# Attention's set-up: fills on GpSimd, first rows loaded beside the weights, first rows normalised on VectorE

**Trace summary.** The page is one execution under the profiler, slowest core; times in us unless marked ns, Lnnn a source line. Parts: engine busy times, 40 slices in busy tenths (PEclk is TensorE's granted clock), DMA queues, the critical chain, the costliest instruction groups (busy, mean ns, idle before and its releaser), DMA issues. The chain is left out here.

```text
span 5193.4 us, 136697 instructions
## 1 busy us (share of the span) xinstructions
PE 4847.4 (93%) x38519; PEld 3622.6 (70%) x38519; DVE 3936.1 (76%) x9088; ACT 3769.2 (73%) x8417; POOL 3416.4 (66%) x6649
## 2 busy tenths in 40 slices
PE   4999999999999999999999999996999999999998
PEld 3677677777677777777777777674777777777776
DVE  4666667766667667676677666675899999999999
ACT  2777777777777777777777677775778788777887
POOL 5455555555555555564565555554899989989998
PEclk9999999999999999999999999998999999999999
DMA  2666676666676676666666666666112112112112
GB/s 75 159 167 160 155 171 157 162 168 153 160 168 160 163 169 162 161 159 161 163 158 163 164 157 157 167 161 177 50 67 68 67 67 72 67 67 69 66 67 68
DMA packets 343448, 681.83 MB, mean 131 GB/s; under 512 B 70188, under 2 KB 109352, under 8 KB 342632
## 3 DMA queue, kind: packets, MB, share of 16 engines
q1 hardware_dynamic: 334832, 670.38, 50.9%
q10 hardware_dynamic: 7800, 2.01, 0.2%
HBM read 174.66 MB, written 108.53 MB: 55 GB/s over the span
## 5 line engine op out<-in xcount | busy, mean ns | idle before, releaser
L684 DVE TENSOR_REDUCE neg_max<-ps_s 128x4 f32<-128x1024 f32 x975 | 1189.6, 1220 | 550.2 <-PE ps_s L385 542.8
L530 ACT ACTIVATE prob<-ps_t 128x1024 f32<-128x1024 f32 x972 | 995.1, 1024 | 491.3 <-PE ps_t L401 485.4
L422 PE MATMUL ps_o<-prob,v_sb 128*32 128x256 f32 x7776 | 1027.9, 385 | 15.9 <-ACT prob L530 15.8
L1291 ACT ACTIVATE scaled<-ps_y,gate 128x128 f32<-128x128 f32 x3072 | 887.0, 388 | 114.6 <-PE ps_y L1233 101.5
L1408 DVE SCALAR_TENSOR_TENSOR part<-ps_y,gate,part 128x128 f32<-128x128 f32 x2304 | 790.1, 343 | 35.7
L401 PE MATMUL ps_t<-st 97*128 97x256 f32 x3888 | 664.5, 293 | 42.7 <-DMA st<-max_rows 42.5
L385 PE MATMUL ps_s<-st 96*128 96x256 f32 x3900 | 663.8, 293 | 30.0 <-DVE neg_max L684 21.1
L422 PE MATMUL ps_r<-prob,ones 128*32 128x256 f32 x5184 | 685.3, 385 | 0.0
L401 PEld LDWEIGHTS ps_t<-st 97*128 97x128 f32 x3888 | 546.1, 190 | 177.5 <-DMA st<-max_rows 82.6
L666 DVE SCALAR_TENSOR_TENSOR nat<-ps_w,qk_bias,nat 128x512 fp32r<-128x512 f32 x492 | 366.6, 745 | 371.3 <-ACT nat L569 371.3
L1233 PE MATMUL ps_y<-e_hi,t_hi 128*128 128x512 f32 x1536 | 555.3, 443 | 90.0 <-DVE part L1408 61.6
(11 more groups left out here) (174 smaller groups left out, 11544.0 us busy)
## 6 DMA issues: line engine op xcount, KB each, us to landing
st<-nat SPq DMA_DIRECT2D x1312, 192.0 KB, 4.0
st<-nat SPq DMA_DIRECT2D x1312, 96.0 KB, 3.3
t_in<-mixed SPq DMA_DIRECT2D x105, 512.0 KB, 3.7
out_dram<-t_out SPq DMA_DIRECT2D x192, 256.0 KB, 2.2
y<-in_x_dram SPq DMA_DIRECT2D x152, 256.0 KB, 2.8
acc<-in_x_dram SPq DMA_DIRECT2D x148, 256.0 KB, 3.1
mixed<-acc SPq DMA_DIRECT2D x111, 256.0 KB, 2.6
mixed<-acc SPq DMA_DIRECT2D x185, 128.0 KB, 2.4
```

The costliest lines, as they stand in the source:

```text
L422: mm = pe.matmul(bank[first:first + HD, cols], left, prob[:, h, half * SEQ:(half + 1) * SEQ], start=(half == 0), stop=(half == 1), tile_po ...
L530: act.activation(prob[:, 2 * pair:2 * pair + 2, :].rearrange("p h s -> p (h s)"), ps_t[:], ACT.Exp, scale=SCALE).then_inc(exp_done, 1)
L684: dve.tensor_reduce(neg_max[:, k % 2, 4 * pair:4 * pair + 4], ps_s[:].rearrange("p (a t) -> p a t", a=4), AX.X, ALU.max, negate=True).then ...
L1291: last = act.activation(scaled[:, p, slot % 2, e - ON_DVE, :], ps_y[y][1][:, (e - ON_DVE) * D:(e - ON_DVE + 1) * D], ACT.Copy, scale=gate[ ...
```

**Timings so far.**

| what | value |
|---|---|
| median of 3 runs | 5196.22 us (5193.24 to 5198.47) |
| the profiled execution | 5195.2 us, span 5193.4 us |
| busy in the span | PE 93%, DVE 76%, ACT 73%, POOL 66% |
| 0 to 25.46 us (set-up), busy | PE 7.18, DVE 18.46, POOL 2.28 us |
| 25.46 to 110 us (lead-in), busy | PE 29.09, DVE 27.86, ACT 27.14, POOL 61.09 us |
| 200 to 1000 us (loop), busy | PE 771.12, DVE 554.64, ACT 575.28, POOL 450.32 us |
| two fills of `acc`, 128 x 2048, GpSimd | 3.55 us, from 25.46 us |
| first small operation of row group 0 on GpSimd | 31.09 us |
| its first pass over the rows | 34.86 us |
| first scores (L385) | 111.55 us |

**Reference program.**

```python
def _ln_c(v, eps=1e-6):                       # along each row of 128
    m = jnp.mean(v, axis=-1, keepdims=True)
    s = jnp.var(v, axis=-1, keepdims=True)
    return (v - m) / jnp.sqrt(s + eps)

x = x + _L0_conv_ref(_ln_c(x), Wq, Wk, Wv, ln_gamma, ln_beta)
# _L0_conv_ref: 9 x 9 overlapping windows of 16 x 16 pixels (step 14) of each image;
# layer norm over the 192 channels of a pixel (times gamma, plus beta), q, k, v,
# softmax attention with 6 heads, windows added back and divided by their count
t = t + _L0_ffn_ref(_ln_t(t), ...)            # 8 experts, the best 2 of each token
```

**Modification.** Three parts. The fills of `st` (now only the half of the row that the keys use) and of the lower part of `acc` go from VectorE to GpSimd in the set-up block, and the fills of `acc` that stood at the head of GpSimd's lead-in go there too. The loads of row groups 0 and 1 are issued in the set-up block, behind the weights; the scaled weights, which lay in `y`, lie in `nat`. In the lead-in (k < 0) VectorE applies the rows' scale, behind that step's row statistics; GpSimd still computes it. TensorE's bias matmuls wait for `w_step` 2 instead of 3.

```diff
-        scaled = y[:, 0, :, :]...
+        spare = nat[:, 0, 0, :, :, :].bitcast(F32)
+        scaled = spare[:, 0, :, :]...
...
 # set-up, sync
+                for q in range(EARLY):                      # EARLY = 2
+                    four_rows(sp, q, 0, q * QROWS * W)
 # set-up, gpsimd
+                pool.wait_ge(const, 9)
+                for i, slot in enumerate(st):
+                    pool.memset(slot[96:97, :, HEADS:2 * HEADS, :].bitcast(F32), 1.0).then_inc(cleared, 1)
+                    pool.wait_ge(cleared, i + 1)
+                pool.memset(acc[LOW:128, 0, 1, :], 0.0).then_inc(cleared, 1)
+                pool.wait_ge(cleared, SLOTS + 1)
+                for n in range(2):
+                    pool.memset(acc[:, 1, n, :], 0.0).then_inc(tail_copied, 1)
 # set-up, tensor
-                pe.wait_ge(w_step, 3)
+                pe.wait_ge(w_step, 2)
 # set-up, vector
-                for slot in st:
-                    dve.memset(slot[96:97, :, :, :].bitcast(F32), 1.0)
-                dve.memset(acc[LOW:128, 0, 1, :], 0.0)
...
 # lead-in, vector
+                def first_rows(group):
+                    rows = y[:, group % 2, :, :]
+                    dve.wait_ge(row_ready, group + 1)
+                    dve.tensor_tensor(rows, rows, row_tmp[:, 3, :].unsqueeze(2).broadcast_to([128, 6, W]), ALU.mult
+                                      ).then_inc(rows_scaled, 1)
+                    dve.wait_ge(rows_scaled, group + 1)
+                    dve.tensor_tensor(rows, rows, row_tmp[:, 4, :].unsqueeze(2).broadcast_to([128, 6, W]), ALU.add
+                                      ).then_inc(y_done, 1)
...
                     for group in groups_beside(k, STATS_AT):
                         row_statistics(turn, group)
+                    if k < 0:
+                        for group in groups_beside(k, ROWS_AT):
+                            first_rows(group)
 # lead-in, gpsimd
-                def normalise_rows(turn, group):
+                def normalise_rows(turn, group, by_dve):
                     n, par = GROUPS_A_TURN * turn + group, group % 2
                     pool.wait_ge(row_counts, n + 1)
                     wait(pool, y_done, n)
...
+                    if by_dve:
+                        return
...
-                        normalise_rows(turn, group)
+                        normalise_rows(turn, group, k < 0)
...
-                for n in range(2):
-                    pool.memset(acc[:, 1, n, :], 0.0).then_inc(tail_copied, 1)
```

More of the change, by code:

```diff
@@ L44 @@
 EDGE = 2 * WIN
+EARLY = 2
 COPIES, SINGLE = 12, 4
@@ L210, in attention, with four_rows @@
         w_slot = y_pix[:, 0, :, :, :].rearrange("p a b c -> p (a b c)").rearrange("p (n q) -> p n q", n=2)
-        scaled = y[:, 0, :, :].rearrange("p r w -> p (r w)").rearrange("p (n q) -> p n q", n=2)
-        scaled_v = y[:, 1, :, :].rearrange("p r w -> p (r w)")[:, 0:2 * C].rearrange("p (n q) -> p n q", n=2)
+        spare = nat[:, 0, 0, :, :, :].bitcast(F32)
+        scaled = spare[:, 0, :, :].rearrange("p c s -> p (c s)").rearrange("p (n q) -> p n q", n=2)
+        scaled_v = spare[:, 1, :, :].rearrange("p c s -> p (c s)")[:, 0:2 * C].rearrange("p (n q) -> p n q", n=2)
         beta_wide = o_sb[:, 0, :, 0:128]
+        y_in = [sem(f"y_in{i}") for i in range(2)]
+        tail_copied = sem("tail_copied")
+        def four_rows(sp, par, b, first):
+            half = QROWS // 2 * W
+            sp.dma_start(y[:, par, 0:4, :].rearrange("p r w -> p (r w)"),
+                         x_hi[b][:, bass.ds(first, QROWS * W)]).then_inc(y_in[par], 16)
+            for i in range(2):
+                sp.dma_start(y[i * LOW:(i + 1) * LOW, par, 4:6, :].rearrange("p r w -> p (r w)"),
+                             x_low[b][:, bass.ds(first + i * half, half)]).then_inc(y_in[par], 16)
         w_in = sem("w_in")
         const = sem("const")
+        cleared = sem("cleared")
         w_turned = sem("w_turned")
@@ L308, in attention @@
         x_in = [sem(f"x_in{p}") for p in range(2)]
-        y_in = [sem(f"y_in{i}") for i in range(2)]
         row_counts = sem("row_counts")
         row_ready = sem("row_ready")
+        rows_scaled = sem("rows_scaled")
         y_done = sem("y_done")
@@ L333, in attention @@
         pool_step = sem("pool_step")
-        tail_copied = sem("tail_copied")
         stored = [sem(f"stored{p}") for p in range(2)]
@@ L767, in load_rows @@
                     b, first = m // NWIN, m % NWIN * (STEP * W) + q * QROWS * W
[L768 to L773, removed]
+                    four_rows(sp, q % 2, b, first)
                 def store_rows(turn, band, chunk):
@@ L814, in window @@
                     for group in groups_beside(k, LOAD_AT):
-                        load_rows(turn, group // QROWS, group % QROWS)
+                        if k >= 0 or group >= EARLY:
+                            load_rows(turn, group // QROWS, group % QROWS)
                     band, w = k // NWIN, k % NWIN
```

**Predicted.** The prediction took a chain of short steps on all engines to bound the start, and TensorE, busy 96%, what follows. Net 11 - 4 = 7 us, slightly less with group 7's rows, led to 5189.5 us, range 5184 to 5195.5.

**Outcome.** The edit hardly moved the run time (-0.23%).

| what | before | after |
|---|---|---|
| median device time, 18 runs each | 5194.7 us (5181.18 to 5201.58) | 5180.5 us (5171.39 to 5190.98) |
| ratio | | 0.9977 (95% interval 0.9969 to 0.9984) |
| profiled execution, its span | 5195.2 us, 5193.4 us | 5189.1 us, 5187.3 us |
| end of the set-up block, busy in it | 25.46 us: DVE 18.46, POOL 2.28 | 20.54 us: DVE 8.54, POOL 13.06 |
| lead-in up to the first scores, busy | 86.09 us: DVE 27.86, POOL 62.33 | 84.27 us: DVE 40.43, POOL 38.37 |

The ratio puts the gain at 12 us (8 to 16: 0.0023, 0.0031 and 0.0016 of 5194.7). The profiled execution after lies 8.6 us above its kernel's median, so its span alone would tell of half the gain.

What follows compares the result with a forecast made beforehand.

Steps and rivals of the forecast that it cites:

- The lead-in starts 11 us earlier, less half a microsecond: Set-up block: earlier bias matmuls and the vanished wait for rows together gain 11 us, less perhaps half a microsecond in the barrier.
- bias matmuls 7.0 us earlier: Set-up block: waiting only for the copy, not the scaling, TensorE's bias matmuls start at 12.7 instead of 19.69 us.
- 4.5 us of a wait that goes: End of set-up: the early-loaded rows already lie in SBUF, so VectorE's 4.50 us wait for them goes.
- Rows on VectorE give back 4 us up to the first scores: Lead-in: group 6's rows hold VectorE, the second pair's lower half waits; first scores slip some 4 us against the earlier start.
- the forecast carried 0.3: Lead-in, first four groups: faster passes save 1.0 us per group, but waits for GpSimd's scale leave only 0.3 us.
- way to slower: Lead-in: last four groups each delay the chain 3.8 + 1.9 us, 23 against 11 gained, giving 5208 us; slower 0.03.
- A net of 7 us at the first scores: Up to the first scores: 11 us gained minus 4 given back is 7, slightly less with group 7's rows.
- Behind them ... nothing changes, so what the start gains or loses reaches the end nearly whole: After the first scores at 111.55 us: TensorE is busy 96% of the time, so the start's gain survives nearly whole.

**Why the prediction was wrong.**

Forecast were 5189.5 us and, as the likeliest outcome, no change beyond 0.2%, in a range of 5184 to 5195.5. Measured were 5180.5 us and a ratio of 0.9977 (0.9969 to 0.9984): faster, and below the range.

**The main cause of the gain is the set-up block.** With the fills on GpSimd, the early loads and the early bias matmuls alone, and the rows left on GpSimd, the kernel took 0.9973 (0.9961 to 0.9986) of the time before; with the rows on VectorE alone 1.0002 (0.9990 to 1.0013). In the trace of the whole change the first row statistics start at 20.57 us instead of 29.68: 4.9 us of this came with the fills and the earlier bias matmuls, 4.2 with the early loads.

**The lead-in starts 11 us earlier, less half a microsecond: too much by about 1.4 us.** It was 9.1. The forecast added bias matmuls 7.0 us earlier to 4.5 us of a wait that goes, which is 11.5 rather than 11; the bias matmuls came 4.9 us earlier (19.69 to 14.77). The forecast had GpSimd idle and its fills free. These did end near 14 us, as forecast (14.08). But while GpSimd filled `acc`, two small copies of VectorE waited for it: four copies took 2.77 us in place of 0.77, and all that follows came 2 us later. That the wait for the rows, 4.50 us, would go was right; taking the early loads out again brought back 4.53.

**Rows on VectorE give back 4 us up to the first scores: right in kind, too large.** It is 2.6 us with the new set-up (first scores at 102.18 us without the rows' part and 104.81 with it) and 1.3 us with the old one (111.55 and 112.89). VectorE waits in order for a scale of GpSimd while work that is ready stands behind it: 3.74 us in front of the rows of the seventh group of four image rows. Through the first four groups the faster passes gained 1.0 us, where the forecast carried 0.3: with the new set-up, the pixel statistics of the fourth group came at 66.90 us with the rows on VectorE and at 67.89 with the rows on GpSimd. The forecast's way to slower, 23 us lost because each of the last four groups holds up the chain, did not come: VectorE did wait 3.80 and 3.74 us for two of them, but the first scores lost 2.6 us in all.

**A net of 7 us at the first scores: right in number, by luck.** 111.55 to 104.81 is 6.74; the two errors, 1.4 us each, cancelled.

**"Behind them ... nothing changes, so what the start gains or loses reaches the end nearly whole": this is the step that failed.** The loop of attention did keep its pace (3466 to 3469 us from ScalarE's first copy of the scores' row maxima to attention's last output in seven of eight traces, 3476 in the other). But two stages did not stay as they were. TensorE's clock was at 1.2 GHz over the first scores in every trace of the kernel before, and in those of the change it had risen, or rose soon: 1.3 us more by the first copied maxima, in the mean of three traces and two. Over eight traces of five kernels the time from the first scores to these maxima follows the mean granted clock in it, from 6.72 us at 1.00 to 9.01 at 0.67. And the experts, whose code was not touched, took 1603.7 us from attention's last output to the end in the mean of three traces before and 1599.2 in two after, 4.5 us less. With 6.7 + 1.3 + 4.5 = 12.5 us the sum comes to the 12 us that the ratio gives (8 to 16). That sum is of two and three traces; within it the loop's pace is taken as equal, and one trace of the change lost 7 us there. So the agreement is no proof of the 4.5 us.

**The level was taken from too few runs.** The forecast started from 5196.22 us, the median of three; over 18 runs the kernel before has 5194.7, with single runs from 5181 to 5202. Of the 9.0 us between 5189.5 and 5180.5 this is 1.5. Another 5.3 are the gain of 12 us in place of 6.7, and the 2.2 left are the difference between the two medians (14.2 us) and the gain by the ratio.

What stays open is why the experts run in the faster of two patterns, which differ by 0.17 us in where an operation of VectorE starts beside an addition of GpSimd. All four traces with the new set-up have it and all three before have the other, but a run with the old set-up and the rows on VectorE had it for six turns of eight. That the change sets it is not shown: the seven traces fit it, and the kernel before, with no edit, had a median of 5185.6 us in another comparison, where no trace of so short an execution tells which pattern it had.

**What to carry to other kernels.**

A set-up of a few dozen small steps in front of a bound loop is worth its whole length: move fills off the engine that the chain runs through, and issue the first loads with the weights, as here for 9 us out of 5195. But place long fills of GpSimd where VectorE isn't copying, or they hold the chain that they were to free. And an operation moved to a faster engine that works in order brings its wait along: there it blocks work that was ready.

**What the runs showed of the hardware.**

- A VectorE copy of 128 x 192 numbers, 0.25 us when GpSimd is idle, took 1.93 us beside a GpSimd fill of 128 x 2048 that ran from 12.16 to 14.08 us; the copy ended at 14.18. The fill stayed nearly as quick (1.92 us against 1.81 alone). The Trainium skill, page "SBUF — State Buffer", section "Who interferes with whom", says of VectorE instructions that use the pair of ports shared with GpSimd, as a copy can: "Whoever issues first gets the shared pair for the whole instruction"; the trace agrees, as the fill started 0.09 us ahead.
- In the experts a subtraction of 128 x 16 numbers took 165 ns where it started ahead of a GpSimd addition and 705 ns where it started 0.05 us behind it. The same section of that page of the Trainium skill has an instruction with two SBUF inputs on VectorE contend with one of GpSimd that reads SBUF; the traces agree for these two operations.
- A shift of 0.17 us between the two engines (the subtraction 0.12 us ahead of the addition, or 0.05 behind it) went on through eight turns of the experts. From ScalarE's first reading of an expert product to its last they took 1521.2, 1518.9 and 1520.3 us in the three traces with one pattern throughout, 1517.0 to 1517.9 in the four with the other, and 1519.2 in a trace with six turns of the latter.
- A fill of one partition costs by its length: 6144 numbers on VectorE took 5.18 us and 2048 on each of 64 partitions 1.76 us; two fills of one partition with 3072 on GpSimd took 5.36 us together.
